# One row count for all chunks of the quantised down projection, without VectorE's one-column memsets and with new order lists

### What does this kernel compute?

```python
def _forward(x, Wq, bq, Wk, bk, Wv, bv, Wq2, bq2, Wk2, bk2, Wv2, bv2, Wo, bo, gamma, beta):
    q = x @ Wq + bq
    k = x @ Wk + bk
    v = x @ Wv + bv
    q = _split_heads(q @ Wq2 + bq2)
    k = _split_heads(k @ Wk2 + bk2)
    v = _split_heads(v @ Wv2 + bv2)
    q = jax.nn.elu(q) + 1.0
    k = jax.nn.elu(k) + 1.0
    S = jnp.einsum('bhld,bhle->bhde', k, q)
    out = jnp.einsum('bhmd,bhde->bhme', v, S)
    qks = jnp.einsum('bhld,bhld->bhl', q, k) + EPS_QK
    ...
    out = out @ Wo + bo
    y = x + out
    ...
    return gamma * (y - mu) * jax.lax.rsqrt(var + EPS_LN) + beta

def _L0_ffn_ref(x, w_gate, w_up, w_down):      # w_gate, w_up: 704 x 256, w_down: 256 x 704
    def fp4_quant_dequant(x):
        xb = x.reshape(shape[:-1] + (shape[-1] // BLOCK, BLOCK))      # BLOCK = 16
        scale = jnp.max(jnp.abs(xb), axis=-1, keepdims=True) / 6.0
        scale = jnp.maximum(scale, jnp.float32(1e-12))
        idx = jnp.searchsorted(_MID, jnp.abs(xb / scale))
        q = _GRID[idx] * jnp.sign(xb / scale) * scale
        return q.reshape(shape)
    def fp4_linear(x, w):
        return jnp.einsum('bsk,nk->bsn', fp4_quant_dequant(x), fp4_quant_dequant(w))
    gate = fp4_linear(x, w_gate)
    y = fp4_linear(x, w_up)
    h = jax.nn.silu(gate) * y
    return fp4_linear(h, w_down)

# x: (32, 512, 256); mod = silu(c) @ wmod gives sa, ca, ga, sb, cb, gb for each batch
h = _layernorm(x) * (1 + ca) + sa
x = x + ga * _forward(h, ...)
h = _layernorm(x) * (1 + cb) + sb
x = x + gb * _L0_ffn_ref(h, w_gate, w_up, w_down)
```

### Which lines change?

The last chunk of the hidden layer, columns 640 to 703, was turned as 128 rows by 64 columns and multiplied with 64 rows. It is now turned and multiplied as the 128 columns 576 to 703. Their first 64 were already in chunk 4, so rows 0 to 63 of the last chunk of both parts of the turned down weight are set to zero once at the start by GpSimd, and the weight's own 64 rows move to partitions 64 to 127. In `means`, VectorE no longer writes one column of `wait_pad` ahead of `bn_aggr`; the waits stay, in front of `bn_aggr`. All five order lists are laid out anew: the same steps, with some of them moved by mostly one to three places. The lists are cut here.

```diff
@@ -35,120 +35,121 @@
 
 ORDER = {
     "sync": """
-        shift:0:3 shift:1:3 shift:2:3 residual:0:3 residual:0:1 residual:1:3 residual:1:1 residual:2:1 residual:2:3
-        residual:3:2 residual:3:1 residual:3:3""",
+        shift:0:3 shift:1:3 shift:2:3 residual:0:3 residual:0:1 residual:1:3 residual:1:1 residual:2:3 residual:2:1
+        residual:3:1 residual:3:2 residual:3:3""",
...
-        attend:1:0 turn_tail:-:0.0 attend:1:1 gate_up:0:0.0 project_o:1:0 gate_up:0:0.1 project_o:1:1 turn_tail:-:0.1
-        spread_ln:1:0 project_o:1:2 project_o:1:3 turn_h:2:0 gate_up:0:1.0 gate_up:0:1.1 turn_hidden:0:0 project_qk:2:0
...
+        attend:1:0 turn_tail:-:0.0 attend:1:1 gate_up:0:0.0 project_o:1:0 spread_ln:1:0 gate_up:0:0.1 turn_tail:-:0.1
+        project_o:1:1 project_o:1:2 project_o:1:3 turn_h:2:0 gate_up:0:1.0 gate_up:0:1.1 turn_hidden:0:0 project_qk:2:0
...
@@ -206,7 +207,6 @@
 
 
         x_in = sb("x_in", [P, T, D])
-        wait_pad = sb("wait_pad", [P, 6])
         stat1 = sb("stat1", [P, T, 6])
         mv1 = sb("mv1", [P, T, 2])
         ve1, nm1, rstd1, nmr1 = (sb(n, [P, T]) for n in ("ve1", "nm1", "rstd1", "nmr1"))
@@ -388,8 +388,8 @@
                 a, z = GU_PIECES[unit]
                 return [(bank[4 + 2 * (unit % 2) + k][:, 0:(z - a) * P], [w[:, k, a * P:z * P] for w in wgu])
                         for k in range(KC)]
-            return [(d_bank[0:DTAIL if j == DC - 1 else P, j % 2 * D:(j % 2 + 1) * D],
-                     [w[0:DTAIL if j == DC - 1 else P, j] for w in wdn])
+            return [(d_bank[P - DTAIL if j == DC - 1 else 0:P, j % 2 * D:(j % 2 + 1) * D],
+                     [w[P - DTAIL if j == DC - 1 else 0:P, j] for w in wdn])
                     for j in range(2 * (unit - DOWN), min(DC, 2 * (unit - DOWN) + 2))]
 
         def turned_before(unit):
@@ -544,6 +544,8 @@
                 link(pool.affine_select(out=batch_ident[:], in_=batch_ident[:], compare_op=ALU.not_equal,
                                         fill=1.0, base=-base, pattern=[[-1, NB]], channel_multiplier=1))
             link(pool.memset(rows[:].bitcast(F32), 0.0))
+            for w in wdn:
+                link(pool.memset(w[0:P - DTAIL, DC - 1].bitcast(F32), 0.0))
             link(pool.tensor_copy(sel[:], batch_ident[:].unsqueeze(2).broadcast_to([P, NB, P])))
             link(pool.memset(head_mask[:], 1.0))
             mask = head_mask[:].rearrange("p (h e) -> p h e", e=HEAD)
@@ -886,7 +888,6 @@
                 tiles = tiles_of(groups, k)
                 reached(dve, f"bn{n}_ready", b, T, tiles[-1])
                 reached(dve, "ve2_ready" if n == 2 else f"nm{n}_ready", b, groups, k, groups)
-                dve.memset(wait_pad[:, 2 * n - 2 + k:2 * n - 1 + k], 0.0)
                 for t in tiles:
                     dve.bn_aggr(mv[:, t], stat[:, t]).then_inc(S[f"mv{n}_ready"], 1)
 
@@ -1360,10 +1361,11 @@
                             last = pe.transpose(dst[:, (g - a) * P:(g - a + 1) * P],
                                                 gu_a[:, g * D + n * P:g * D + (n + 1) * P], ident[:])
                     else:
-                        w, j = dst.shape[0], 2 * (unit - DOWN) + n
+                        j = 2 * (unit - DOWN) + n
                         for k in range(KC):
-                            last = pe.transpose(dst[:, k * P:(k + 1) * P], dn_a[:, k * I + j * P:k * I + j * P + w],
-                                                ident[:])
+                            first = k * I + min(j * P, I - P)
+                            last = pe.transpose(d_bank[:, (j % 2 * KC + k) * P:(j % 2 * KC + k + 1) * P],
+                                                dn_a[:, first:first + P], ident[:])
                 last.then_inc(U["w_mm"], 1)
 
             def spread_g(b, _):
@@ -1486,9 +1488,9 @@
                         reached(pe, "hqT_lo_ready", b, T, t)
                     h_reached(pe, "hq_ready", b, h_whole(b, t))
                     for j in range(DH, DC):
-                        w = DTAIL if j == DC - 1 else P
-                        last = pe.transpose(turned_[0:w, (j - DH) * P:(j - DH + 1) * P],
-                                            hq[:, t % 2, j * P:j * P + w], ident[:])
+                        first = min(j * P, I - P)
+                        last = pe.transpose(turned_[:, (j - DH) * P:(j - DH + 1) * P],
+                                            hq[:, t % 2, first:first + P], ident[:])
                 if x:
                     b, t = x
                     if b == 0 and t == 0:
@@ -1539,9 +1541,8 @@
                     reached(pe, "f_o_ready", b, T, t, 1)
                 pairs = []
                 for j in range(DH) if h == 0 else range(DH, DC):
-                    rows_ = slice(0, DTAIL if j == DC - 1 else P)
                     parts, k = (hqT, j) if h == 0 else (tailT, j - DH)
-                    pairs += three(parts, wdn, (rows_, t % 2, k), (rows_, j))
+                    pairs += three(parts, wdn, (slice(None), t % 2, k), (slice(None), j))
                 for n, (a, w) in enumerate(pairs):
                     last = pe.matmul(d_bank[:, 0:D], a, w, start=h == 1 and n == 0,
                                      stop=h == 0 and n == len(pairs) - 1)
```

### Where does the old version spend its time?

One profiled execution on the slowest core, in us unless ns is written; L12 is line 12 of the kernel. 1 busy time (PEld: TensorE's weight loads), 2 busy tenths in 40 slices (PEclk: granted clock), 3 DMA queues, 4 the chain that ended last, 5 costly groups with the idle time before them and its releaser, 6 DMA issues. The chain is left out here.

```text
span 259.5 us, 4639 instructions; the slowest of 8 cores (253.4 to 259.5 us)
## 1 busy us (share of the span) xinstructions
PE 239.2 (92%) x1450; PEld 211.4 (81%) x1450; DVE 217.3 (84%) x482; ACT 131.1 (51%) x249; POOL 169.0 (65%) x196
## 2 busy tenths in 40 slices
PE   7889979899979999999999999999999788999984
PEld 6863658888758998999799989989999667889873
DVE  3579995788997899989889999888899896897861
ACT  2154443537658766736658486443536335445330
POOL 7344552808586835896975489698477969674461
PEclk9689995599999999999999999999999999999999
DMA  6995000110002000000110000200000200101002
GB/s 174 292 325 195 3 1 0 39 45 1 1 3 81 1 0 3 0 3 1 28 57 0 1 4 0 81 0 3 1 4 0 81 3 0 42 4 40 0 0 83
DMA packets 3488, 10.36 MB, mean 40 GB/s; under 512 B 644, under 2 KB 900, under 8 KB 3208
## 3 DMA queue, kind: packets, MB, share of 16 engines
q1 hardware_dynamic: 3464, 10.06, 11.9%
HBM read 7.96 MB, written 2.10 MB: 39 GB/s over the span
## 5 line engine op out<-in xcount | busy, mean ns | idle before, releaser
L1262 PE MATMUL bank<-wgu_hi,tailT_hi 128*128 128x352 f32 x128 | 42.6, 333 | 2.6 <-issue 1.6
L1262 PE MATMUL bank<-wgu_hi,tailT_lo 128*128 128x352 f32 x128 | 41.3, 323 | 0.0
L1262 PE MATMUL bank<-wgu_lo,tailT_hi 128*128 128x352 f32 x128 | 41.2, 322 | 0.0
L647 POOL TENSOR_TENSOR hq<-hq_t,hq_ds 128x704 f32<-128x704 f32 (+1 forms) x17 | 24.4, 1435 | 22.3 <-DVE hq_t L1229 22.3
L638 POOL TENSOR_TENSOR hq_v<-hh,hq_r 128x704 f32<-128x704 f32 (+1 forms) x17 | 22.6, 1330 | 12.9 <-DVE hq_r L1215 12.9
L1262 PEld LDWEIGHTS bank<-wgu_hi,tailT_hi 128*128 128x128 f32 x128 | 24.0, 188 | 5.3 <-DVE hh L1190 2.0
L855 ACT ACTIVATE sg<-bank 128x352 f32<-128x352 f32 x32 | 14.8, 463 | 21.2 <-PE bank L1262 19.4
L1262 PEld LDWEIGHTS bank<-wgu_lo,tailT_hi 128*128 128x128 f32 x128 | 24.1, 188 | 0.1
L1262 PEld LDWEIGHTS bank<-wgu_hi,tailT_lo 128*128 128x128 f32 x128 | 24.0, 188 | 0.0
L846 ACT ACTIVATE tailT_hi<-bank 128x512 fp32r<-128x512 f32 (+1 forms) x18 | 9.9, 549 | 26.1 <-PE bank L1498 21.3
L1190 DVE TENSOR_TENSOR hh<-sg,bank 128x352 f32<-128x352 f32 x32 | 16.5, 515 | 4.4 <-ACT sg L855 2.0
(11 more groups left out here) (201 smaller groups left out, 762.2 us busy)
## 6 DMA issues: line engine op xcount, KB each, us to landing
x_in<-in_x SPq DMA_DIRECT2D x4, 512.0 KB, 3.3
out<-y_out SPq DMA_DIRECT2D x7, 256.0 KB, 2.1
gu_x<-in_gate_up_raw SPq DMA_DIRECT2D x2, 512.0 KB, 7.9
qk_w<-in_qk_pack SPq DMA_DIRECT2D x1, 1024.0 KB, 9.0
m_rest<-in_mod_rest SPq DMA_DIRECT2D x1, 1024.0 KB, 14.0
v_w<-in_v_pack SPq DMA_DIRECT2D x1, 768.0 KB, 15.9
dn_x<-in_down_raw SPq DMA_DIRECT2D x1, 704.0 KB, 18.0
m_first<-in_mod_first SPq DMA_DIRECT2D x1, 512.0 KB, 5.8
```

Source lines behind the costliest of these rows:

```text
L647: pool.tensor_tensor(blocks(hq[:, t % 2, c]), blocks(hq_g[:, c]), spread(hq_ds[:, t % 2, g]), ALU.mult).then_inc(S["hq_ready"], 1)
L1262: last = pe.matmul(out_, a, w, start=n == 0, stop=n == len(pairs) - 1)
```

### How fast was the old version?

| | before |
|---|---|
| median of 3 runs | 260.5 us (259.99 to 278.36) |
| the profiled execution | 261.35 us, span 259.5 us on its slowest core (core 7) |
| cores, span | 253.4 to 259.5 us, granted TensorE clock 0.961 to 0.985 |
| TensorE busy, share of the span | 239.2 us, 92% |
| VectorE | 217.3 us, 84% |
| GpSimd | 169.0 us, 65% |
| ScalarE | 131.1 us, 51% |
| tiles whose 64-row chunk is multiplied from 105 to 195, 195 to 225, after 225 us | 7, 4, 5 |

### What was expected?

TensorE was taken to bound the kernel up to about 195 us, with alternating waits on GpSimd, VectorE and matmuls behind. Savings 2.8 + 1.0 + 0.5 + 0.3 = 4.6 us take 260.5 to about 255.9 us, range 252.8 to 259.5.

### What happened to the run time?

The kernel needs nearly the same time, 0.47% less.

The changed kernel takes 258.91 us (median of 7 runs) against 260.5 us (now the median of 7 runs too); the ratio of the undisturbed runs is 0.9953, 95% interval 0.9936 to 0.9969. So by the ratio the change gains 1.2 us, where 4.6 were forecast.

The account below looks back on a forecast made before the run.

Parts of the forecast that it names:

- 4.3 were counted: 128-row chunk over 16 tiles: 2.8 us in the full stretch, about 1.0 up to 225 us, 0.5 for the last five.
- the 64-row chunk costs 0.4 us a tile in changes of row count: Last chunk on TensorE: 128 rows throughout shorten 4 steps by 0.09 to 0.10 us, 0.4 us per tile.
- 2.8 us for the tiles where TensorE is full, 1.5 us for the others: Seven tiles in TensorE's full stretch save 2.8 us; four up to 225 us about 1.0, the last five together 0.5.
- dropped memsets, 0.3 us: VectorE's 20 dropped memsets last 1.2 us, mostly in its slack; 0.3 us was counted on the path.
- GpSimd's two new memsets, taken as nothing: GpSimd's two new memsets stand early, before it waits for data, and were counted as costing nothing.
- the new lists are neutral, give or take 1.5 us: The new order lists mostly swap neighbours; their effect was taken as zero, give or take 1.5 us.
- The strongest other way: VectorE has 9.4 us free of 90: TensorE's saving becomes waits, time stays 261.0 us; no chance of its own given.

### Why was the prediction right on the cost of the chunk and wrong in its size?

**The main cause.** The change gained 1.2 us and not 4.6 because its new order lists, taken as neutral, lose about 2 us; the rest of the miss is that the 128-row chunk is worth 3.0 us where 4.3 were counted, and the dropped memsets nothing. On the kernel before, the lists alone take 262.5 us (1.0077 of before, 1.0049 to 1.0106). Most of the loss is one pair of steps: TensorE's list puts the second bias step of the set-up, which needs a result t_v of VectorE, ahead of the first batch's key and query products, which are ready. TensorE waits 1.74 us for t_v with the ready work behind it, and on six of eight cores finds half the clock when it goes on; on the two slowest cores the half clock then lasts 10.2 us. With this pair alone swapped back the changed kernel takes 256.6 us (0.983 of before, 0.974 to 0.992), with no wait for t_v and no core at half clock for more than 6.8 us there. The swap does not win back the whole start: with 3.4 us at half clock it takes 50.7 to 50.9 us, against 52.2 to 52.7 in the changed kernel and 49.0 to 50.3 before. The slowest core of the changed kernel shows how wait and clock come together (windows; PEclk is the granted clock):

```profile
core 6: us, PE busy (x) PEld busy (x) DVE busy (x) ACT busy (x) POOL busy (x), PEclk, DMA share, GB/s
30.00:37.00 7.00, 7.00 (x31) 5.70 (x31) 6.25 (x13) 2.96 (x5) 5.58 (x6) 1.00 0.00 0
37.00:41.00 4.00, 2.32 (x16) 2.05 (x14) 4.00 (x6) 3.64 (x4) 2.93 (x3) 1.00 0.01 2
41.00:51.30 10.30, 10.05 (x44) 9.54 (x45) 5.12 (x10) 2.56 (x4) 3.44 (x5) 0.50 0.00 0
51.30:55.00 3.70, 3.70 (x23) 3.09 (x21) 3.70 (x4) 0.89 (x2) 3.70 (x2) 1.00 0.37 142
```

TensorE is full up to 37 us, busy 2.32 of the next 4 us, and then works 10.3 us at a clock of 0.50. The Trainium skill, "TensorE: Matmul & The Clock Gate", Part 1, has the array's clock fall to 1.2 GHz after TensorE has been idle; the trace agrees in the order of things on six cores, and on the other two the same wait (1.74 and 1.82 us) is followed by the full clock. Why some cores have no half clock there, others 3.4 us and others 10.2 us is not explained by any run here.

**Why t_v comes late** can be read in VectorE's timeline on core 1 of the changed kernel.

```profile
37.08 0.67 DVE L1050 SCALAR_TENSOR_TENSOR f_qk<-e_qk,bank 128x512 f32<-128x512 f32 x1
37.67 2.33 DVE L1011 SCALAR_TENSOR_TENSOR gu_x<-gu_a,gu_v 128x768 f32<-128x768 f32 x1
39.93 0.34 DVE L972 TENSOR_SCALAR t_v<-bank,v_cols 128x4 f32<-128x4 f32 x2
```

The same step and t_v on core 1 of the kernel before:

```profile
34.57 0.95 DVE L1010 SCALAR_TENSOR_TENSOR gu_x<-gu_a,gu_v 128x768 f32<-128x768 f32 x1
39.02 0.35 DVE L971 TENSOR_SCALAR t_v<-bank,v_cols 128x4 f32<-128x4 f32 x2 [0.91 <-PE bank L1262]
```

A step of the weights' quantisation (gu_x) now stands directly in front of the two short instructions that TensorE needs, and lasts 2.33 us; in the kernel before it was done long ahead, and t_v began as soon as the matmuls that it reads (from 38.03 us, for 0.95 us) had ended. In the changed kernel these matmuls end at 38.58 us, so 1.35 us of the 1.74 us go by while VectorE is at gu_x. GpSimd's timeline on the same core shows what ran beside it:

```profile
35.24 2.58 POOL L570 TENSOR_TENSOR dn_v<-dn_x,w_r 128x1408 f32<-128x1408 f32 x1
37.79 1.40 POOL L604 TENSOR_TENSOR qk_prod<-f_qk 128x256 f32<-128x256 f32 x2
```

The step gu_x starts inside this run of GpSimd's instructions and ends at 40.00 us, 0.8 us behind its end; so it does on all eight cores of the changed kernel. On the slowest core of before, where gu_x takes 4.42 us, it ends at 37.02 us and GpSimd's run at 36.20 us, 0.8 us again. Both the place in VectorE's list and the longer duration were read, not tested by a run.

**Step: the 64-row chunk costs 0.4 us a tile in changes of row count.** Right. The six matmuls of the last two chunks span 1.08 us before and 0.79 to 0.80 us after, the step behind them 0.22 and 0.12 us: 0.39 us. The Trainium skill, "TensorEngine Tiling (Array Packing)", Key Properties, says that changing the tiling mode drains TensorE. The trace agrees that a change costs time: where the row count changes, the starts are 0.20 to 0.22 us apart, elsewhere 0.12 us.

**Step: 2.8 us for the tiles where TensorE is full, 1.5 us for the others.** Right on the first with the new lists, too high on the second; with the old lists too high on both. From the first gate and up projection to the end the kernel with the new lists alone takes 176.0 us and with the chunk and no memsets 173.0 us: 3.0 of 4.3 us. 2.7 us of that stand at the first gate and up projection of the eleventh tile, behind eight last chunks that save 3.1 us by their steps; the other eight chunks, also 3.1 us by their steps, add 0.3 us. Behind 195 us TensorE is busy 51.21 of 62.10 us only, and what its steps save there goes into longer waits. With the old lists the same chunk is worth 1.7 us of this stretch (176.3 to 174.6), and 1.9 us of the time (0.9928 of before, 0.9896 to 0.9959). Why the chunk is worth more with the new lists stays open: with the old lists up to the first gate and up projection and the new ones behind, the tiles take 175.0 us and more, against 173.0 us with the new lists throughout.

**Step: dropped memsets, 0.3 us.** Nothing that can be measured: the changed kernel with them put back is at 0.9953 of before, as without them, and its tiles are not slower (172.5 to 172.9 against 173.0 us). With the old lists the two kernels with and without them differ by 0.6 us (0.9928 and 0.9906 of before), inside the intervals. GpSimd's two new memsets, taken as nothing, cost nothing that shows: with the chunk and the old lists the start takes 49.2 to 50.6 us at 3.4 us of half clock, 49.0 to 50.3 us before.

**Step: the new lists are neutral, give or take 1.5 us.** This is the step that failed most. They are two things at once: at full clock they lose 1.9 us before the first gate and up projection (48.4 to 50.3 us), and they make the chunk worth 1.3 us more in the tiles. Taken for the whole time, lists alone cost 2.0 us, chunk and memsets with the old lists bring 2.4 us (0.9906 of before, 0.9872 to 0.9940), and together the change brings 1.2 us, 0.8 us more than both added. That is on the side of the help in the tiles, but the intervals are wider than this 0.8 us.

**The strongest other way**, saved TensorE time that turns into waits for VectorE, was there in part. With the chunk, without the memsets and with the old lists, the nine last chunks up to 196 us give a lead of 2.3 us over the kernel before and the seven behind add nothing; at the end it is 1.8 us. One core waits 2.1 us in front of a gate and up group at 200.5 us, which takes 0.4 us of that lead, and meets 3.4 us at half clock on the next 14 matmuls, which takes 1.4 us more there. In the 4.30 us up to the end of that wait and a little beyond (197.0 to 201.3 us) GpSimd is busy 4.02 us and VectorE 3.85 us; which of them TensorE waited for, the profile does not show.

### What carries over to other kernels?

When lists of four engines are laid out anew, read each place where an in-order engine now meets a step that needs a fresh result of another engine while ready work stands right behind it: here one such pair cost the changed kernel about 2 us (258.9 against 256.6 us; by the ratios 3 us, with a wide interval), more than the 1.2 us that it gained in all. Price a short idle spell of TensorE with the half clock that may follow it, above all where dense matmuls come next. Keep the row count of neighbouring matmuls equal, by zero rows if need be, where TensorE is full.

### What did the runs show of the hardware?

- A change from 128 to 64 rows and back costs four late steps, 0.39 us in all, at full clock; with zero rows the 128-row form costs the same 0.28 us for each matmul as the 64-row form.
- The stretches at half clock are 3.4, 6.8, 10.2 or 13.7 us long and differ between cores that run the same program: in the trace of the changed kernel the start has none on two cores, 3.4 us on four and 10.2 us on two, and takes 50.3 to 50.6, 52.2 to 52.7 and 54.0 us accordingly, though all eight have the same wait of 1.7 to 1.8 us. The two cores with 10.2 us are the slowest of the eight.
- The same VectorE instruction (gu_x, 128x768, fp32) lasts 0.95, 2.33 or 4.42 us. Where it is long, it started inside a run of GpSimd's instructions and ended 0.8 us behind that run.
- With the pair of steps swapped back no core of the trace has a half-clock stretch in the tiles, while five of eight have one in the changed kernel, at 205 to 213 us. Such a stretch costs 0.7 us there.
